# A two-layer attention and LoRA-FFN kernel on eight cores: the LoRA product in front, and own-tile maxima masked by VectorE's maximum, one a group

## The chip, the cores and the metric

The kernel runs on the 8 cores of one Trainium2 chip. Each core computes half of one batch item's output rows and exchanges nothing with the others. The metric is the device time of the slowest core in microseconds. TensorE is called PE, VectorE DVE, ScalarE ACT, GpSimd POOL and SyncE SP, as in the profile.

## The reference

Input `x` is 4 x 512 x 512 (batch, tokens, hidden). Four residual blocks follow each other, each on a layer norm without weights:

```
x = x + attention_a(norm(x))    # 32 heads of 16, 8 key groups, causal, rotary base 1e6, biases
x = x + ffn(norm(x))            # 512x512 product + bias, plus a LoRA mixture
x = x + attention_b(norm(x))    # the same shapes, rotary base 1e4, no biases
x = x + ffn(norm(x))            # the same weights as the first ffn

# ffn: probs = softmax(x @ router_w.T); ax = x @ A_w.T
#      mixed[q] = sum over e, r of ax[r] * cores[e, r, q] * probs[e]
#      result = x @ W_base.T + b_base + 2 * mixed @ B_w.T
# attention: scores = where(key <= query, q.k * scale, min); softmax over keys; times v; output product
```

## The kernel before

Tokens lie in tiles of 128 rows. Tiles 0 to 3 are the four tiles of the batch item; every core computes the first attention and the first ffn on all four, since the second attention needs the keys of all. Tiles 4 and 5 are the core's own 256 rows, for which it computes the second attention and ffn. Heads go in two halves `hf` of four key groups each.

Float32 products are made of three rounded ones: operands are split into a high part (ACT copies to fp32r) and a low part (DVE, or POOL for later weights, subtracts). The first weight matrix w1 comes in four chunks, two a half; chunks 0 and 1 serve the first half of the first product, 2 and 3 the second. ACT makes `w_hi` (L634), DVE `w_lo` (L1197).

For a softmax the kernel needs each row's maximum before the exponentials. A step "nat" makes scores with queries as rows (L865) for a block `j` of queries in one of four PSUM banks `work`. Where two groups fit into one bank, a second matmul (L874) adds the mask -1e30 from `neg_sb` or, for the own tiles, `neg_own_sb`, and DVE reduces both groups in one instruction (L1114). This is so in tile 4. Where one group fills the bank, as in tile 5, DVE adds the mask and takes the maximum in one masked-maximum instruction (L1110, mask `seen_own_sb`), which is followed by a read of its accumulator. PE turns the maxima of a half (step MT, L881), ACT negates them, SP's DMA puts them into a spare row of QT (L486), and then the scores with keys as rows (L896), their mask (L901), ACT's exponentials (L687) and the products with V (L915) follow.

The LoRA weights `cores` and `B_w` are multiplied once (step lora, L943) into `ctx_ps`, and ACT copies the product to `lora_sb` (L733). The first PV product needs that bank free. `keep_warm` (L922) issues products whose result nobody reads: WARM_START ahead of all, WARM_SECOND before the transposes of tile 1, WARM_MAXIMA ahead of each of four nat steps of tile 0.

The order on every engine is written out by hand in `ORDER` as strings of letters, one a step: c transposes of x (xT), d QKV, e rotary add, f split, g query and key transposes (QT), h nat, i MT, j scores (S), k PV, w lora, s F24, t mix, u transposes of u, v F, J the LoRA product and residual (L), A, B statistics and offset of the third norm, C to G the keys of layer 2 (xP, KV, addK, splitK, KT2), I and H a weight chunk on ACT, and on DVE or POOL or SP. Each engine runs its string in order and waits on semaphores; a bank's user waits until its last user drained it.

Of the kernel before, what the change touches and what calls it, by code (L numbers as in the profile page):

```python
# [218 lines left out]
def units_of(step):  # L219
# [7 lines left out]
    if kind == "O":  # L227
# [6 lines left out]
        "ccddddgwhhhghhihhhgicjjjdhjhjjhcdghjjhhkihdgjjhkhhjjjhijhjgmmjjhhkknnjjjhohomkihjhjhjhjhjjhjdjjjhhkgjjmkihhjjh"  # L234
        "jjhjhkkhjjjhnjnjoojhjjgkkihjjhjhrkjhjjhmjjjsjjhhjjmkknjjjhjjnoojrukkisvJurjjjvjjJjjjmkkjjjsjjCjjjCnkkDmdnoouvJ"
        "DrGdsCgvuGJDhghhChdhiDhGdhgjGhjjhhjjhijjjhhkhjhjjjhjgkihjjhjhkkjhjjmjhjjhjjhjjhjkkimjjjnnjjkkjjjojjjojjjkkjjjr"
# [1 line left out]
    "vector": spelled("vector",
        "ababIIccIIddeafedfdehhhebhhfhhhabcdhhehfcdhhhlfehfdhhhhhlmmehhlnnhhomhhhhhhfdhhlepmhhhhhfhhnnloqhphhhqrhhmlshh"
        "mnthnorpqstJrlAJBABsmCCltnmnDEopdeqFJABrDEfstFCdefJAhBhhDEChFdhehDEfFhdehhhhfhhhhhlhhhlhmhhhhmlnnopqrlmmnnopsq"  # L240
        "trJstJ"),
    "scalar": spelled("scalar",
        "IbIbccIIffgfgifwbgcijjIbjjcjgfIijfjjgjjjjijjgjjjnnjjIjifjjjjjjjjjjgjiIjjjfjjjjjnjnjjjjgqijIjjjrqjjjjIjjjjjjnsj"
        "jIjjnIjjuriqsjujrjjjjjjBBjjjsjjjCjjnCDdnuFqfrDGBdFsCgufGDgBCFdiDfGFdgGjjjjjifjjjjjjjgjijjjjjjjjjjjIIjjjijjnjjj"
        "jjnjjjjjjjqjjjjjrjjnnsqursu"),
    "gpsimd": spelled("gpsimd",
        "aadddadaeedddIIIeedppIqqIIIIpAAqDdpqADdADdDdIIpqpq"),
    "sync": spelled("sync",
        "HiiHiiHHiiHiHHHHHiJJiiiiJJJJ"),
# [20 lines left out]
def program(nc, x, w1, b1, w2, wd, bd, wf, bf, cores_t, bw_t, cos, sin, cosk, sink, ident, sel, neg, neg_own,  # L270
            eye, later, later_own, tail, tail_own, out):
    with ExitStack() as ctx:
# [484 lines left out]
        def _(pe):  # L757
# [97 lines left out]
            def natural(n, hf, j, pair):  # L855

                keys, diagonal, layer = keys_of(n, j), key_step(n), layer_of(n)
                minus = neg_own_sb if own_tile(n) else neg_sb
                last_keys = [("KT2", t) for t in range(key_tiles(n))][-SHARE:] if own_tile(n) else [("KT", n, hf)]
                units = natural_units(n, hf, j, pair)  # L860
                for unit in units:
                    gs = unit[4]
# [67 lines left out]
            for step in ORDER["tensor"]:  # L930
# [15 lines left out]
                elif kind == "nat":  # L946
                    if at == [0, 0, 0, 0]:
                        pe.wait_ge(masks_loaded, 16 * 5)
                    if at[:2] == [0, 0]:
# [50 lines left out]
                elif kind == "xP":  # L1000
# [371 lines left out]
```

## Time and profile before

| what | us |
|---|---|
| median of 3 runs (lowest, highest) | 228.49 (227.62, 229.18) |
| profiled execution: its time | 227.69 |
| its span, slowest core | 225.9 |
| spans of the 8 cores | 223.4 to 225.9 |
| busy: PE, DVE, ACT, POOL | 212.6, 159.5, 140.8, 71.2 |

The profile shows one execution on the slowest core, core 7. Times in its rows count from the span's start. PE's busy time overlaps, since matmuls are pipelined, so the busy share is an upper reading. "Idle before" names the wait that ended last.

### The profile page before, as it was taken

What the parts mean: (1) busy time and instruction counts of PE and PEld (TensorE: products, weight loads), DVE (VectorE), ACT (ScalarE), POOL (GpSimd) and SP (SyncE); (2) the same over time, 40 slices, a digit from 0 to 9 for tenths busy, and PEclk for the clock granted to TensorE, in tenths of its full rate; (3) what the DMA queues carried; (4) which work ended last, traced back from release to release, by engine and by line L of the source; (5) the groups of instructions that cost most, each with busy time, mean ns of one, the idle gap of its engine ahead of it and who ended that gap; (6) DMA issues with size and microseconds to landing.
All of it is one profiled execution on the core that took longest, in us unless ns stands there. A gap on an engine that the chain in (4) does not pass through costs nothing.

```text
span 225.9 us, 4025 instructions; the slowest of 8 cores (223.4 to 225.9 us)
## 1 busy us (share of the span) xinstructions
PE 212.6 (94%) x1374; PEld 153.8 (68%) x1374; DVE 159.5 (71%) x482; ACT 140.8 (62%) x299; POOL 71.2 (32%) x88
## 2 busy tenths in 40 slices
PE   6499989999999999999999999999999999798993
PEld 5379767876667556567669659998875665454881
DVE  1298976999979899599544645777889996234551
ACT  2462687678747586796936791397396869475140
POOL 3914618209062200266341612253220007111020
PEclk9799999999999999999999999999999999999998
DMA  5897003000500020023161000000000000100011
GB/s 128 245 225 230 3 3 96 3 1 1 192 6 3 0 74 0 0 73 99 44 176 37 25 0 3 0 0 4 1 1 6 0 1 0 51 0 1 3 44 49
DMA packets 7252, 10.32 MB, mean 46 GB/s; under 512 B 2144, under 2 KB 3760, under 8 KB 7232
## 3 DMA queue, kind: packets, MB, share of 16 engines
q1 hardware_dynamic: 7232, 10.06, 15.5%
q8 instruction: 11, 0.18, 0.3%
q14 instruction: 9, 0.07, 0.1%
HBM read 8.91 MB, written 0.52 MB: 42 GB/s over the span
## 4 chain that ended last, share of the span: by engine, by line
PE 77%; DVE 7%; DMA 6%; ACT 4%; SPq 2%; issue 2%; POOL 0%; DVEq 0%; ACTq 0%
PE scores L896 12%; PE ctx_ps L915 11%; PE work L795 10%; PE work L865 9%; PE work L812 9%; PE work L818 8%; PE work L814 8%; PE scores L901 4%; DMA probs<-in_w 4%; DVE work L1110 3%; DMA QT<-minus_max 2%; PE work L997 1%; ACT QT L609 1%; PE work L998 1%; SPq L444 1%
## 5 line engine op out<-in xcount | busy, mean ns | idle before, releaser
L687 ACT ACTIVATE probs<-scores 128x512 f32<-128x512 f32 (+1 forms) x128 | 66.2, 571 | 24.1 <-PE scores L896 12.7
L896 PE MATMUL scores<-QT,KT 128*128 128x512 f32 (+1 forms) x128 | 46.2, 428 | 1.2 <-DMA QT<-minus_max 1.2
L865 PE MATMUL work<-KT,QT 128*128 128x384 f32 (+11 forms) x144 | 42.2, 380 | 0.9 <-ACT KT L666 0.6
L1110 DVE CUSTOM_DVE_ANT_0 work<-work,seen_sb 128x288 f32<-128x288 f32 (+7 forms) x64 | 34.7, 609 | 2.9 <-PE work L865 2.7
L865 PEld LDWEIGHTS work<-KT,QT 128*128 128x128 f32 x144 | 25.5, 190 | 8.4 <-DVE rowmax L1110 2.0
L915 PE MATMUL ctx_ps<-probs,V 128*32 128x512 f32 (+1 forms) x256 | 29.9, 573 | 0.0
L525 POOL TENSOR_TENSOR rstd<-veps,neghalf 128x1 f32<-128x1 f32 x14 | 7.8, 558 | 65.7 <-DVE veps L1035 65.7
L896 PEld LDWEIGHTS scores<-QT,KT 128*128 128x128 f32 x128 | 23.5, 190 | 7.0 <-DMA QT<-minus_max 2.1
L544 POOL TENSOR_TENSOR rot<-qk,sin_sb 128x160 f32<-128x160 f32 (+1 forms) x24 | 13.8, 593 | 32.4 <-DVE qk L1056 23.3
L1114 DVE TENSOR_REDUCE rowmax<-work 128x2 f32<-128x128 f32 (+7 forms) x48 | 20.0, 464 | 2.8 <-PE work L874 2.6
L812 PE MATMUL work<-w_hi,xT_hi 128*128 128x384 f32 (+1 forms) x64 | 20.3, 334 | 0.7 <-DVE w_lo L1197 0.3
L814 PE MATMUL work<-w_lo,xT_hi 128*128 128x384 f32 (+1 forms) x64 | 18.8, 310 | 0.0
L1110 DVE CUSTOM_DVE_ANT_0 work<-work,seen_own_sb 128x320 f32<-128x320 f32 (+3 forms) x32 | 17.8, 627 | 0.0
L568 POOL TENSOR_TENSOR wd_lo<-stage,wd_hi 128x1024 fp32r<-128x1024 f32 x4 | 9.5, 2399 | 20.7 <-ACT wd_hi L634 20.7
L609 ACT ACTIVATE QT<-work 128x512 fp32r<-128x512 f32 x24 | 13.0, 598 | 3.3 <-PE work L795 3.2
L812 PEld LDWEIGHTS work<-w_hi,xT_hi 128*128 128x128 f32 x64 | 12.2, 190 | 2.8 <-issue 1.2
L617 ACT ACTIVATE xn<-x_sb,offset,rstd 128x512 f32<-128x512 f32 x12 | 9.8, 815 | 6.5 <-DVE offset L1041 6.4
L1110 DVE DVE_READ_ACCUMULATOR2_ANT rowmax<- 128x1 f32 x96 | 13.8, 143 | 0.0
L1033 DVE BATCH_NORM_STATS2 stats<-x_sb 128x6 f32<-128x512 f32 x12 | 8.3, 689 | 7.6 <-DMA x_sb<-in_x 7.4
L915 PEld LDWEIGHTS ctx_ps<-probs,V 128*32 128x32 f32 x256 | 6.1, 108 | 10.5 <-ACT probs L687 5.0
L812 PE MATMUL work<-wf_hi,fT_hi 128*128 128x268 f32 x48 | 12.6, 292 | 0.0
L901 PE MATMUL scores<-later_sb,eye_sb 128*128 128x512 bf16 x32 | 12.5, 390 | 0.0
(124 smaller groups left out, 436.7 us busy)
## 6 DMA issues: line engine op xcount, KB each, us to landing
stage<-in_w SPq DMA_DIRECT2D x6, 384.0 KB, 3.5
stage<-in_wd SPq DMA_DIRECT2D x4, 512.0 KB, 4.3
stage<-in_wf SPq DMA_DIRECT2D x2, 536.0 KB, 5.6
x_sb<-in_x SPq DMA_DIRECT2D x4, 256.0 KB, 5.8
probs<-in_w SPq DMA_DIRECT2D x2, 384.0 KB, 9.0
x_own<-x_sb SPq DMA_DIRECT2D x4, 128.0 KB, 2.7
out_x<-x_own SPq DMA_DIRECT2D x2, 256.0 KB, 2.1
b_sb<-in_b SPq DMA_DIRECT2D x1, 384.0 KB, 8.5
```

The costliest lines, as they stand in the source:

```text
L609: nc.scalar.activation(dst, src, ACT.Copy, scale=scale).then_inc(work_drained[BANK_OF[unit]], 1)
L687: nc.scalar.activation(probs[:, s % RING, lo:hi], scores[:, s % SCORE_BANKS, lo:hi], ACT.Exp).then_inc(exp_done, 1)
L795: ins = nc.tensor.transpose(dst[:, k * P:(k + 1) * P], piece, ident[:])
L812: nc.tensor.matmul(dst, turned[0][:, k, columns], weights[0][:, k, first:first + width], start=(opens and k == pieces[0]), stop=False)
L814: nc.tensor.matmul(dst, turned[0][:, k, columns], weights[1][:, k, first:first + width], start=False, stop=False)
L818: ins = nc.tensor.matmul(dst, turned[1][:, k, columns], weights[0][:, k, first:first + width], start=False, stop=(closes and k == pieces[-1]))
L865: ins = nc.tensor.matmul(bank(unit)[:, 0:len(gs) * keys], QT[:, n % QRING, q, j * P:(j + 1) * P], KT[:, layer, gs[0]:gs[-1] + 1, 0:keys], ...
L896: ins = nc.tensor.matmul(scores[:, s % SCORE_BANKS, lo:hi], KT[:, layer, g, i * P:(i + 1) * P], QT[:, n % QRING, g // 2, lo:hi], start=Tru ...
L901: ins = nc.tensor.matmul(scores[:, s % SCORE_BANKS, lo:lo + mask.shape[-1]], eye_sb[:], mask[:], start=False, stop=True)
L915: ins = nc.tensor.matmul(ctx_ps[VW * c:VW * (c + 1), lo:hi], V[:, layer, i, GH * hf + c, :], probs[:, (s + c) % RING, lo:hi], start=(i == ...
L1110: drained(nc.vector.tensor_tensor_reduce(bank(unit)[:, 0:keys], bank(unit)[:, 0:keys], seen[:, BANK - keys:BANK], 1.0, MASKED, ALU.add, AL ...
L1114: drained(nc.vector.tensor_reduce(rowmax[:, hf, e:e + len(gs), gs[0] % GH // 2, j], bank(unit)[:, 0:len(gs) * keys].rearrange("p (g k) -> ...
```

## The change

- The step lora moves from behind the first query transposes to behind the very first transposes on PE. Its two input DMAs are issued right after chunk 0. Its copy on ACT comes after seven exponentials.
- WARM_START is 14 instead of 10, WARM_SECOND 3 instead of 8; WARM_MAXIMA and its products are gone.
- In tile 4 the mask matmuls are gone. DVE masks and maximises each group by its own instruction, so two a bank. `neg_own_sb` and its DMA are gone.
- All five strings of `ORDER` are new, from the start to the middle of layer 2. The last 80 or so steps are as before.

```diff
-WARM_START, WARM_SECOND, WARM_MAXIMA = 10, 8, 2
+WARM_START, WARM_SECOND = 14, 3
...
     "tensor": spelled("tensor",
-        "ccddddgwhhhghhihhhgicjjjdhjhjjhcdghjjhhkihdgjjhkhhjjjhijhjgmmjjhhkknnjjjhohomkihjhjhjhjhjjhjdjjjhhkgjjmkihhjjh"
+        "cwcddddghhhghhihhhgicjjjdhhjjchdghjjhhkihdgjhjjkihhjjhjhjmgjhjjmnkkhnohomjjjhhkihjhjhjhdjjjhhkhjjjgjjmkihhjjjh"
...
             chunk(0)
+            sp.dma_start(cores_sb, cores_t).then_inc(lora_loaded, 16)
+            sp.dma_start(bw_sb, bw_t).then_inc(lora_loaded, 16)
             chunk(1)
...
-            sp.dma_start(cores_sb, cores_t).then_inc(lora_loaded, 16)
-            sp.dma_start(bw_sb, bw_t).then_inc(lora_loaded, 16)
             tile(2)
...
-            sp.dma_start(neg_own_sb[:], neg_own).then_inc(layer2_loaded, 16)
...
+                    full = len(gs) == 1 or own_tile(n)
                     ins = nc.tensor.matmul(bank(unit)[:, 0:len(gs) * keys], QT[:, n % QRING, q, j * P:(j + 1) * P],
-                                     KT[:, layer, gs[0]:gs[-1] + 1, 0:keys], start=True, stop=len(gs) == 1)
-                    if len(gs) == 1:
+                                     KT[:, layer, gs[0]:gs[-1] + 1, 0:keys], start=True, stop=full)
+                    if full:
                         close_unit(ins, unit)
                 for unit in units:
-                    if len(unit[4]) == 1:
+                    if len(unit[4]) == 1 or own_tile(n):
                         continue
...
-                    if at[:2] == [0, 0]:
-                        keep_warm(WARM_MAXIMA, sel_sb[:], sel_sb[:].unsqueeze(1).to_broadcast([P, BANK // P, P]))
...
-                if len(gs) == 1:
+                if len(gs) == 1 or own_tile(n):
                     seen = seen_own_sb if own_tile(n) else seen_sb
-                    drained(nc.vector.tensor_tensor_reduce(
-                        bank(unit)[:, 0:keys], bank(unit)[:, 0:keys], seen[:, BANK - keys:BANK], 1.0, MASKED, ALU.add, ALU.max,
-                        rowmax[:, hf, e, gs[0] % GH // 2, j:j + 1]), unit)
+                    for k in range(len(gs)):
+                        part = bank(unit)[:, k * keys:(k + 1) * keys]
+                        ins = nc.vector.tensor_tensor_reduce(
+                            part, part, seen[:, BANK - keys:BANK], 1.0, MASKED, ALU.add, ALU.max,
+                            rowmax[:, hf, e + k, gs[0] % GH // 2, j:j + 1])
+                    drained(ins, unit)
                     return
```

ACT at the start of the program, before: `w_hi` is the high part of a weight chunk, `xn` a normalised tile, `xT_hi` the high part of its transposes.

```order
L634 ACT_TABLE_LOAD
L634 ACTIVATE w_hi<-stage 128x2x384 [waits chunk_loaded0]
L617 ACTIVATE xn<-x_sb,offset,rstd 128x512 [waits offset_ready0]
L634 ACTIVATE w_hi<-stage 128x2x384 [waits chunk_loaded1]
L617 ACTIVATE xn<-x_sb,offset,rstd 128x512 [waits offset_ready0]
L623 ACTIVATE xT_hi<-work 128x4x128 [waits work_filled0]
L623 ACTIVATE xT_hi<-work 128x4x128 [waits work_filled1]
L634 ACTIVATE w_hi<-probs 128x2x384 [waits chunk_loaded2]
L634 ACTIVATE w_hi<-probs 128x2x384 [waits chunk_loaded3]
```

ACT at the start, of the change:

```order
L615 ACT_TABLE_LOAD
L615 ACTIVATE xn<-x_sb,offset,rstd 128x512 [waits offset_ready0]
L632 ACTIVATE w_hi<-stage 128x2x384 [waits chunk_loaded0]
L632 ACTIVATE w_hi<-stage 128x2x384 [waits chunk_loaded1]
L621 ACTIVATE xT_hi<-work 128x4x128 [waits work_filled0]
L615 ACTIVATE xn<-x_sb,offset,rstd 128x512 [waits offset_ready0]
L632 ACTIVATE w_hi<-probs 128x2x384 [waits chunk_loaded2]
L632 ACTIVATE w_hi<-probs 128x2x384 [waits chunk_loaded3]
L621 ACTIVATE xT_hi<-work 128x4x128 [waits work_filled1]
```

The first normalised tile now goes ahead of chunk 0, and chunks 2 and 3 ahead of the drain of tile 1's transposes.

DVE at the start of tile 4's maxima, before (`stats`, `offset` belong to the third norm of tile 3, `ropedk` to the keys of layer 2):

```order
L1033 BN_STATS stats<-x_sb 128x6 [waits work_drained0]
L1034 BN_AGGR mv<-stats 128x2 [waits dve_mark]
L1035 TENSOR_SCALAR veps<-mv 128x1 [waits dve_mark]
L1114 TENSOR_REDUCE rowmax<-work 128x2 [waits work_filled0]
L1114 TENSOR_REDUCE rowmax<-work 128x2 [waits work_filled1]
L1041 TENSOR_SCALAR offset<-mv,rstd 128x1 [waits rstd_ready2]
```

DVE at the same place, of the change:

```order
L1029 BN_STATS stats<-x_sb 128x6 [waits work_drained1]
L1030 BN_AGGR mv<-stats 128x2 [waits dve_mark]
L1031 TENSOR_SCALAR veps<-mv 128x1 [waits dve_mark]
L1084 TENSOR_TENSOR ropedk<-k,cosk_sb 128x128 [waits work_drained3]
L1037 TENSOR_SCALAR offset<-mv,rstd 128x1 [waits rstd_ready2]
L1108 ISA work,rowmax<-work,seen_own_sb 128x64 [waits work_filled2]
L1108 ISA rowmax 128x1
L1108 ISA work,rowmax<-work,seen_own_sb 128x64
L1108 ISA rowmax 128x1
L1108 ISA work,rowmax<-work,seen_own_sb 128x64 [waits work_filled3]
L1108 ISA rowmax 128x1
```

A bank's one reduction becomes two masked maxima, each with a read of the accumulator, and a key product's cosine step and the offset come ahead of them.

PE in layer 2, of the change, where it turns to u, the input of the LoRA mixture (before, `u` stood behind the eleven F rows that here follow it, and `k2slot` ahead of the `lora_sb` products):

```order
L793 MATMUL work<-ident_sb,u 128x128 [waits work_drained0,u_ready]
L810 MATMUL work<-wf_hi,fT_hi 128x268 [waits work_drained1]
L812 MATMUL work<-wf_lo,fT_hi 128x268
...
L816 MATMUL work<-wf_hi,fT_lo 128x268 x4
L993 MATMUL work<-lora_sb,uT 128x268 [waits work_drained0]
L994 MATMUL work<-lora_sb,uT 128x244
L793 MATMUL work<-ident_r,k2slot 128x128 [waits work_drained2,slotsk_ready]
```

The transposes of u moved ahead of the last F product of tile 3.

## Rows read from the trace of the kernel before

**Rows 1.** The page: the span and PE's busy time, its share and instructions.
```profile
span 225.9 us, 4025 instructions; the slowest of 8 cores (223.4 to 225.9 us)
...
PE 212.6 (94%) x1374; PEld 153.8 (68%) x1374; DVE 159.5 (71%) x482; ACT 140.8 (62%) x299; POOL 71.2 (32%) x88
```
**Rows 2.** The page's chain that ended last, share of the span by engine.
```profile
PE 77%; DVE 7%; DMA 6%; ACT 4%; SPq 2%; issue 2%; POOL 0%; DVEq 0%; ACTq 0%
```
**Rows 3.** Windows, core 7: length; PE, PEld, DVE, ACT, POOL busy (instructions); clock; DMA; GB/s.
```profile
8.70:12.20 3.50, 3.04 (x10) 2.58 (x11) 1.96 (x5) 1.74 (x3) 2.94 (x6) 0.52 0.86 219
...
24.00:33.00 9.00, 8.05 (x67) 5.93 (x66) 7.75 (x27) 6.70 (x17) 2.75 (x5) 1.00 0.02 4
...
30.00:155.00 125.00, 124.77 (x816) 90.19 (x817) 95.19 (x297) 87.33 (x185) 44.26 (x45) 1.00 0.13 38
156.00:169.50 13.50, 13.03 (x100) 10.60 (x98) 11.10 (x31) 9.12 (x20) 4.59 (x10) 1.00 0.01 1
169.50:189.50 20.00, 19.64 (x133) 11.76 (x131) 19.90 (x70) 14.75 (x32) 1.60 (x1) 1.00 0.01 2
```
**Rows 4.** Timeline of core 7, the start: start, duration, instruction, idle before.
```profile
1.74 4.25 PE L922 MATMUL scores<-KT 128*128 128x512 f32 x10 [1.74 <-POOL KT L511]
...
9.90 3.17 PE L922 MATMUL scores<-KT 128*128 128x512 f32 x8
...
12.91 0.60 PE L795 MATMUL work<-ident_sb,xn 128*128 128x128 f32 x4
...
15.09 0.85 ACT L634 ACTIVATE w_hi<-probs 128x768 fp32r<-128x768 f32 x1 [0.20 <-DMA probs<-in_w]
...
16.99 0.44 PE L812 MATMUL work<-w_hi,xT_hi 128*128 128x384 f32 x1
```
**Rows 5.** Timeline, the start: of core 3, then of core 5.
```profile
7.91 2.10 PE L922 MATMUL scores<-KT 128*128 128x512 f32 x8
...
14.88 1.58 ACT L634 ACTIVATE w_hi<-probs 128x768 fp32r<-128x768 f32 x2
```
**Rows 6.** Cores: span and mean granted clock.
```profile
core 3: 223.4 us, clock 1.000
```
**Rows 7.** Timeline of core 7, maxima of tiles 4 and 5, the last scores.
```profile
168.25 1.29 DVE L1114 TENSOR_REDUCE rowmax<-work 128x2 f32<-128x512 f32 x2 [0.28 <-PE work L874]
169.47 0.50 DVE L1110 CUSTOM_DVE_ANT_0 work<-work,seen_own_sb 128x320 f32<-128x320 f32 x1
...
169.88 0.53 DVE L1110 CUSTOM_DVE_ANT_0 work<-work,seen_own_sb 128x320 f32<-128x320 f32 x1
170.33 0.14 DVE L1110 DVE_READ_ACCUMULATOR2_ANT rowmax<- 128x1 f32 x1
...
177.21 0.73 DVE L1110 CUSTOM_DVE_ANT_0 work<-work,seen_own_sb 128x512 f32<-128x512 f32 x1
177.86 0.14 DVE L1110 DVE_READ_ACCUMULATOR2_ANT rowmax<- 128x1 f32 x1
...
194.93 0.96 PE L896 MATMUL scores<-QT,KT 128*128 128x512 f32 x3 [1.18 <-DMA QT<-minus_max]
```
**Rows 8.** Timeline of core 7, from the LoRA product to the second half's natural product.
```profile
23.63 1.12 PE L943 MATMUL ctx_ps<-probs 16*128 16x512 f32 x2
...
24.65 0.38 ACT L666 ACTIVATE KT<-work 64x256 fp32r<-64x256 f32 x1
...
29.27 0.38 PE L865 MATMUL work<-KT,QT 128*128 128x64 f32 x2 [0.64 <-ACT KT L666]
...
30.77 0.57 ACT L733 ACTIVATE lora_sb<-ctx_ps 128x512 f32<-128x512 f32 x1
```
**Rows 9.** Timeline of core 7: one pair of the own tile's mask products.
```profile
155.51 0.29 PE L874 MATMUL work<-neg_own_sb,sel_sb 128*128 128x128 bf16 x2
```
**Rows 10.** Timeline of core 7: u is made, and tile 4's first maxima.
```profile
150.99 0.35 DVE L1183 SCALAR_TENSOR_TENSOR u<-e,erec,f 128x128 f32<-128x128 f32 x1
...
156.00 0.48 DVE L1114 TENSOR_REDUCE rowmax<-work 128x2 f32<-128x128 f32 x2
```

More of the change, by code:

```diff
@@ L233 @@
     "tensor": spelled("tensor",
[L234 to L236 removed]
+        "cwcddddghhhghhihhhgicjjjdjhhjjchdghjjhhkihdgjhjjkihhjjhjhjmgjhjjmnkkhnohomjjjhhkihjhjhjhdjjjhhkhjjjgjjmkihhjjh"
+        "jjhjjhkhhjjjnknoojhjjgkijhhjjhjrmkkjjjhhjjsrjjhjmkkjhnjjsjhjujjjnkkiuoomvnjjjvjjJjjJjjrkkjsjCjjCjjjukkDmdnoovJ"
+        "DrGdsgCuvJGDghhhChdhiDhGdjhgGhjjjhhjjhjjhikhhkhjjjhgjjjhijjhhkkhjjmjjhjjhjhjjjhjkkimjjjnnjjkkjjjojjjojjjkkjjjr"
         "jjjjkkmmnnoosvurJsvuJ"),
     "vector": spelled("vector",
[L239 to L240 removed]
+        "abacbIIIIdcdeafedfdhhehhebhfhhhabcfdhhhcdehhhlefhdfhhhhhmlhmnefhnlhomhhhhhphdhhhlmhhhhhhhennlfoqhhhhmprlhqhsrh"
+        "mhtnsthnlompqJJAABrBnstClCmDndEoFpqJeArDEBfstdefFCJADBhhhChEhdFehDEfFhdehhhhhfhhhhlhhhlhmhhhhmnnlopqrlmmnnopsq"
         "trJstJ"),
     "scalar": spelled("scalar",
[L243 to L245 removed]
+        "bIIcbIIcffggfifbgcijbjjjjjcIIgjwfifjgjjijjjjjgjnfjjnjjjIiIjjjjjjjjgjijjjjjjjjnnfjjjjgijjjqjjjrjjjqjjrjjjIjjsjn"
+        "IsjjjjjIuiunnIjjjjjjqjjrjBjBjjjsjjjCCDudnFqfDrGFdBsgCufGDgBCdFiDfGFdjgGjjjjjfjjijjjgjjijjjIIjjjjjjjjjjjijjjjjn"
+        "njjjjjjjjjqjjjjjrjjnnsqursu"),
     "gpsimd": spelled("gpsimd",
[L247 removed]
+        "aaddddaadeddeIIdpIIeeqpqIIIIpAAqDdpqDAdADdDdIIpqpq"),
     "sync": spelled("sync",
[L249 removed]
+        "HHiiiiHHiHiiHHHiHiiHJJJJiiJJ"),
 }
@@ L600, in _ @@
                     if at[0] == 0:
-                        pool.wait_ge(layer2_loaded, 16 * 5)
+                        pool.wait_ge(layer2_loaded, 16 * 4)
                     sine_keys(*at)
@@ L873, in natural @@
                     dst = bank(unit)[:, 0:count * keys].rearrange("q (g k) -> q g k", g=count)
-                    close_unit(nc.tensor.matmul(dst[:, :, keys - diagonal:keys], sel_sb[:], minus[:, 0:count, :],
+                    close_unit(nc.tensor.matmul(dst[:, :, keys - diagonal:keys], sel_sb[:], neg_sb[:, 0:count, :],
                                                 start=False, stop=True), unit)
@@ L1004, in _ @@
                     if t == 0:
-                        pe.wait_ge(layer2_loaded, 16 * 5)
+                        pe.wait_ge(layer2_loaded, 16 * 4)
                     turn(step, columns(xn[:, 0, t % 2, :]))
@@ L1257, in _ @@
                     if at[0] == 0:
-                        dve.wait_ge(layer2_loaded, 16 * 5)
+                        dve.wait_ge(layer2_loaded, 16 * 4)
                     cosine["keys", at[0]] = cosine_keys(*at)
@@ L1308, in constants @@
         "neg": padded(natural_mask(keys_seen, query)).astype(bf16),
-        "neg_own": padded(natural_mask(keys_seen_own, query_own)).astype(bf16),
         "eye": np.eye(P, dtype=np.float32).astype(bf16),
```

4 lines of the change are left out of this document (1 added, 3 removed).

## The prediction

> **What bounds the kernel now.** I read the page first. TensorE (PE) is busy for 94% of the span and holds 77% of the chain that ended last [rows 1, 2]. A busy PE is not by itself the bound, so the question for each stretch is what ends last there. The windows split the span into four stretches.
>
> *The start, to about 17 us.* Nothing here is bound by PE work. On core 7, the slowest, the ten warm-up products run from 1.74, at 0.425 us each (4.25 us for ten of 512 columns): that is the lower clock level, 1.2 GHz. PE then idles until the first transposes. The granted clock reads 0.52 in the window from 8.7 to 12.2, and eight more warm-up products take 3.17 us from 9.90; the transposes of the second tile wait behind them until 12.91 [rows 3, 4]. ScalarE (ACT) has the copy of the third weight chunk behind the drain of those transposes, and for the fourth chunk it waits for the DMA until 15.09. The subtraction on VectorE (DVE) releases the product at 16.99 [rows 4]. On core 7 this stretch ends with a landing. On core 5 it ends with PE: both last chunks are copied there from 14.88 in one piece, without a wait for a DMA, so the data lay ready. Core 3 kept the clock at 1.00 and ran its eight warm-up products in 2.10 us [rows 5], and its span is 2.5 us shorter than that of core 7 [rows 6].
>
> *17 to 33 us.* Short waits between PE, ACT and DVE: queries and keys are transposed, ACT drains them, natural products start. 0.95 us of PE idle shows in 24:33 [rows 3].
>
> *30 to 155 us.* PE is busy 124.77 of 125 us [rows 3]. Reordered work here buys or costs tenths, since no visible idle is left to fill.
>
> *The second layer.* In 156:169.5 DVE is idle 2.40 us of 13.5, in 169.5:189.5 it is busy 19.90 of 20 [rows 3]. There its maxima stand back to back to the end of that window. Then PE turns them, SP's DMA carries them into QT, and the scores that need them start at 194.93, with PE idle 1.18 us in front of them until that DMA lands [rows 7]. So from about 169 DVE is the limit and the end follows it one to one. PE has 1.18 us of slack there.
>
> **The change part by part.**
>
> *LoRA product in front.* PE removes 1.12 us at 23.63 and gives it to the start. Where it stood it was free: the first natural product waits for ACT's key copy, which ends at 24.65 + 0.38 = 25.03 [rows 8]. In its new place it stands between the two transposes, where five of the eight half-clock warm-up products go (8 x 0.40 = 3.17 us, now 3): it replaces them and waits for nothing new if its two small inputs land with the first chunks. Its copy on ACT (0.57 us at 30.77) leaves the stretch before the first scores [rows 8]. The cover of the copy is that PV needs it only after four exponentials; if it were late, it costs its own 0.57 us. Its two DMAs move ahead of the second chunk and seven more transfers. They carry 8 + 32 KB; at the 219 GB/s of the window from 8.7 [rows 3] that is 0.18 us more before the fourth chunk lands, and nothing where the DMA queues have room. **+0.15.**
>
> *ACT's order at the start.* The third and fourth chunk no longer stand behind the drain of the second transposes. On core 7 the landing still decides (15.09): 0. On core 5 about 1 us is to be had [rows 5], but that core isn't the slowest in this execution.
>
> *Fourteen warm-up products instead of ten.* 14 x 0.425 = 5.95 us, so they end at 7.7 instead of 6.0. ACT now makes the first normalised tile before the first chunk instead of after it, so the transposes can start at once. PE no longer idles long ahead of them. That may keep the clock up as on core 3; for core 7 this shortens only what lies ahead of the landing: 0.
>
> *No warm-up among the first maxima.* Four pairs of bf16 products of 512 columns go. The first pair stood in the wait for the keys and is worth 0. The others held up the second transposes. With the query drain of hf 1 now ahead of the next split on ACT, and the rope addition behind four maxima on DVE, I step through: the second transposes start about 0.5 us sooner, as two pairs are gone in front of them (2 x 512 columns at 2.4 GHz are 0.43 us a pair), and then wait for a bank that DVE has to free; ACT's query and key copies, which this product waits for, are moved ahead by about 0.65. The first natural product of the second half then starts at 28.6 instead of 29.27 [rows 8]. That is 0.65, bounded by 0 (DVE frees no bank sooner) and 1.3 (three pairs); with the LoRA copy gone from ACT, and its place taken partly by waits, I take **-0.75** at the first scores. It is handed on from there through the PE-bound stretch unchanged.
>
> *The mask products of the own tile.* Eight pairs go. A pair is busy 0.29 us [rows 9], partly under its neighbours, so PE is relieved of at most 8 x 0.29 = 2.3 us and at least of nothing. In a stretch where DVE is the next limit it is worth nothing by itself, which is what I take.
>
> *The maxima of tile 4 on DVE.* 16 reductions of two groups become 32 masked maxima with 32 reads of the accumulator. The reductions step by 0.48 us for two of 128 elements and (169.47 - 168.25) = 1.22 for two of 512 [rows 7, 10]. The masked maximum has no row under 288 columns. With 320 columns it takes 0.45 us to the start of its read (169.88 to 170.33), with 512 it takes 0.65 (177.21 to 177.86), and the next maximum starts together with that read [rows 7]: a slope of 0.20/192 = 1.04 ns a column and 0.117 fixed. That gives 0.18, 0.25, 0.32 and 0.38 us for 64, 128, 192 and 256 columns. Four of each per step: 0.73 against 0.48, 1.53 against 1.22. The steps in between grow alike, about 0.32, so eight steps cost 8 x 0.32 = **2.6 us** of DVE. Lower bound 0.25 x 8 = 2.0. Upper bound, if a short maximum doesn't cover its read: 0.53 + 0.14 instead of 0.45 per pair [rows 7], 32 x 0.22 = 7.0 more. I take 2.6, since the law fits the two lengths.
>
> The Trainium skill, page "VectorE: DVE Perf Modes", section on the TRN2 errata, says that each VectorE instruction pays a fixed extra cost, so that many small ones pay it many times. By its table (120 cycles and the elements, at 0.96 GHz) 16 more instructions cost an estimated 2.0 us. It speaks against this edit, as the rows do.
>
> 2.6 us meets 2.40 us of idle DVE [rows 3], and not all of that is to be had. DVE waits there for ACT, POOL and PE; for PE at 168.25 it is 0.28 [rows 7]. The order moves too: the transposes of u come ahead of the last F product, right after those of the queries, while u itself is made at 150.99 + 0.35 = 151.34 [rows 10]; PE reaches that place 1.5 us of F work sooner than now, ahead of u, and I let it stall 0.6 us there. The first natural product of the tile goes behind the second query transposes, eight of 128 columns. Stepped through with the durations above, the first maximum starts near 157.2 instead of 156.0, the eighth step ends near 170.7 instead of 169.47. **+1.2.** Behind it the saturated DVE stretch is the same work, so the end moves with it. What is late next is the turn of the last maxima, then its DMA and the scores at 194.93.
>
> *The rest* (planned positions in the PE-bound stretch, weight DMAs on SP's queue, where both halves of the first wd now stand ahead of four MT transfers): hidden behind PE, 0; bound 1 us either way, from the 0.23 us idle in 30:155 and the 0.95 in 24:33 [rows 3].
>
> **Sum.** The profiled execution took 227.69 us (span 225.9 and 1.8 around it). 227.69 + 0.15 - 0.75 + 1.2 = 228.3. The median of the runs shown, 228.49, lies 0.8 above it, so the median afterwards is 229.1.
>
> **Rivals.**
> 1. *DVE's idle takes all of it.* For: 2.40 against 2.6. Against: the waits are for other engines. Then +0.2 instead of +1.2: 228.1.
> 2. *The start is worth more.* For: core 3, with the clock up from 7.5 on, ended 2.5 us sooner, and core 5 is held by PE, not by landings [rows 5, 6]. The longer warm-up would make all cores like core 3. With its 2.5 in place of 0.6: 229.1 - 1.9 = 227.2, and 226.2 together with rival 1. The page "TensorE: Matmul & The Clock Gate" of the Trainium skill, section on HAM oscillation, says that a long idle gap puts the array back to half clock and the next burst starts cold; rows 3 and 5 agree.
> 3. *Slower: short maxima don't hide their reads.* It decides from an extra (2.3 - 0.6)/32 = 0.05 us a pair. Half of the upper bound gives 229.1 + 3.5 = 232.6. For: no row under 288 columns. Against: the fixed part is the same at 320 and 512.
> 4. *The clock falls at 24 to 33 us*, where the removed products had filled PE. A half-clock stretch as core 7's (3.5 us [rows 3]) costs up to its half, 1.75: 230.9. Against: PE is busy 8.05 of 9 there, and most of that is work that stays.
> 5. *The change of order doesn't do what its numbers say*: the planned positions wait elsewhere, 1 us either way around 229.1.
>
> **How the numbers follow.** Forecast 0.40, rival 1 0.20, rival 2 0.15, rival 3 0.10, rival 4 0.07, rival 5 0.08. About 1% (2.3 us) is what a measurement of this kernel can tell from no change. Below 226.2: half of rival 2, with a little of 1 and 5, 0.11. Above 230.8: rivals 3 and most of 4, and the tail of the forecast, 0.18. Within 1%: 0.71. The range runs from rival 2 with part of 1 (226.6) to between rivals 4 and 3 (231.5). The forecast's own range is 228.0 to 230.2.
>
> **What would show it.** Right: the warm-up ends near 7.7 and the granted clock stays at 1.00 to 13 us; the first natural product of the second half of tile 0 starts between 28.4 and 29 on the core whose chunk lands at 15.1; DVE's masked maxima of 64 columns step by 0.18 us; the first maximum of 320 columns starts at about 170.1 (169.47 + 1.2 - 0.6), and DVE is busy without a gap from there; the scores that now start at 194.93 start at about 195.5. Wrong: 64-column pairs stepping by over 0.23 us; a granted clock under 1.00 between 20 and 35 us; the slowest core's fourth chunk landing over 1 us away from 15.1; PE idle showing up between 35 and 150 us; maxima of tile 5 that start before 169.

## The result and the profile after

The changed kernel takes 231.25 us (median of 4 executions, 231.19 to 231.49), the kernel before, on the same chip, 228.11 us: a ratio of 1.0133 (95% interval 1.0093 to 1.0173). The range held it, near its upper end; the likeliest case (229.1, within 1%) did not come. It was slower by over 1%, to which I had given 0.18. Executions in which the cores of one die ran at a lower clock and took some per cent longer are left out of every ratio and mean below.

| | before | after |
|---|---|---|
| profiled execution, us | 227.69 | 231.26 |
| spans of its cores, us | 223.4 to 225.9 | 227.4 to 229.1 |
| mean granted clock of its cores | 0.988 to 1.000 | 0.967 to 0.981 |
| first scores (keys as rows), mean of 8 cores, us | 32.79 | 34.52 |
| first scores to the end, median of 8 cores, us | 192.46 | 193.76 |

Of 3.0 us between these two executions, 1.7 lie ahead of the first scores, 1.3 behind. The page, against [rows 1, 2]:

```profile
span 229.1 us, 4014 instructions; the slowest of 8 cores (227.4 to 229.1 us)
...
PE 214.6 (94%) x1341; PEld 155.5 (68%) x1349; DVE 163.0 (71%) x530; ACT 140.0 (61%) x299; POOL 70.8 (31%) x88
...
PEclk9958958999999999999999999999999999999999
...
PE 75%; DVE 12%; ACT 5%; DMA 3%; issue 2%; SPq 1%; POOL 1%; DVEq 0%; ACTq 0%
```

PE executes fewer instructions and is busy 2.0 us longer, at a lower mean clock. The PEclk line has two dips to 5. The windows of core 6, the slowest, with the columns of [rows 3] (the clock is the third number from the right):

```profile
12.00:14.00 2.00, 1.27 (x6) 1.28 (x7) 2.00 (x3) 1.90 (x3) 0.47 (x1) 0.50 1.12 322
...
16.00:18.00 2.00, 2.00 (x8) 2.00 (x7) 0.19 (x2) 0.00 (x0) 0.00 (x0) 0.50 0.79 75
...
24.00:28.00 4.00, 2.53 (x26) 2.28 (x26) 3.84 (x12) 2.33 (x6) 1.50 (x2) 1.00 0.08 30
...
30.00:32.00 2.00, 1.74 (x11) 1.64 (x11) 1.95 (x9) 1.70 (x6) 0.85 (x1) 0.50 0.01 4
32.00:34.00 2.00, 2.00 (x16) 1.86 (x15) 1.73 (x7) 1.04 (x4) 0.00 (x0) 0.50 0.02 4
...
36.00:155.00 119.00, 117.97 (x753) 83.71 (x760) 90.84 (x278) 81.55 (x173) 42.92 (x44) 1.00 0.10 29
157.00:171.00 14.00, 12.95 (x95) 10.81 (x93) 12.72 (x70) 8.25 (x20) 4.27 (x10) 1.00 0.01 3
171.00:191.00 20.00, 19.70 (x122) 12.17 (x123) 19.79 (x74) 15.50 (x34) 5.03 (x3) 1.00 0.17 54
```

Two stretches at half clock (0.50, 1.2 GHz), with PE wholly busy in 16:18 and 32:34. In the kernel before the one fall lay at 8.7 to 12.2 [rows 3], where warm-up products ran and everybody waited for the weights. Between 36 and 155 PE is now idle 1.03 us (0.23 before, in 30:155). The timeline of core 6 shows what PE waits for:

```profile
8.44 0.97 PE L920 MATMUL scores<-KT 128*128 128x512 f32 x3
12.72 1.11 PE L793 MATMUL work<-ident_sb,xn 128*128 128x128 f32 x4 [3.32 <-ACT xn L615]
13.49 0.67 PE L810 MATMUL work<-w_hi,xT_hi 128*128 128x384 f32 x1
13.96 0.52 PE L812 MATMUL work<-w_lo,xT_hi 128*128 128x384 f32 x1
14.28 0.52 PE L810 MATMUL work<-w_hi,xT_hi 128*128 128x384 f32 x1
...
26.62 0.38 PE L863 MATMUL work<-KT,QT 128*128 128x64 f32 x2 [1.47 <-ACT KT L664]
...
55.56 0.27 PE L879 MATMUL work<-ident_sb,rowmax 128*16 128x128 f32 x1 [0.48 <-DVE rowmax L1113]
...
154.59 0.33 PE L793 MATMUL work<-ident_sb,u 128*128 128x128 f32 x1 [0.41 <-DVE u L1182]
...
160.19 0.27 DVE L1108 CUSTOM_DVE_ANT_0 work<-work,seen_own_sb 128x64 f32<-128x64 f32 x1
160.38 0.14 DVE L1108 DVE_READ_ACCUMULATOR2_ANT rowmax<- 128x1 f32 x1
...
173.74 0.53 DVE L1108 CUSTOM_DVE_ANT_0 work<-work,seen_own_sb 128x320 f32<-128x320 f32 x1
...
198.12 0.96 PE L894 MATMUL scores<-QT,KT 128*128 128x512 f32 x3
```

PE is idle 3.32 us ahead of the second transposes, and the products of 384 columns behind them step by 0.32 (13.96 to 14.28), where at full clock they step by 0.17 (core 4 of e3, 13.12 to 13.29). It waits 1.47 us for the keys; then two waits for DVE, at 55.56 and 154.59, that the kernel before doesn't have. A 64-column maximum steps by 0.18 to 0.19, as the pair law said. The first 320-column maximum starts at 173.74 (before 169.47), the scores that stood at 194.93 [rows 7] at 198.12.

### The profile page after: what moved, and what is told of

The parts are those of the page before. It is cut to its first block, busy times and chain, and to the rows that moved or that the text cites. A ratio compares the mean times of both kernels' runs of the same rounds, so it can differ in the third digit from the quotient of the medians.

```text
span 229.1 us, 4014 instructions; the slowest of 8 cores (227.4 to 229.1 us)
## 1 busy us (share of the span) xinstructions
PE 214.6 (94%) x1341; PEld 155.5 (68%) x1349; DVE 163.0 (71%) x530; ACT 140.0 (61%) x299; POOL 70.8 (31%) x88
## 3 DMA queue, kind: packets, MB, share of 16 engines
q1 hardware_dynamic: 7088, 10.03, 15.3%
## 4 chain that ended last, share of the span: by engine, by line
PE 75%; DVE 12%; ACT 5%; DMA 3%; issue 2%; SPq 1%; POOL 1%; DVEq 0%; ACTq 0%
PE scores L894 13%; PE ctx_ps L913 12%; PE work L863 11%; PE work L793 9%; PE work L810 8%; PE work L812 7%; PE work L816 7%; PE scores L899 4%; DVE work L1108 3%; DMA x_sb<-in_x 3%; ACT QT L607 1%; DVE stats L1029 1%; PE work L879 1%; POOL rstd L523 1%; PE work L993 1%
## 5 line engine op out<-in xcount | busy, mean ns | idle before, releaser
L685 ACT ACTIVATE probs<-scores 128x512 f32<-128x512 f32 (+1 forms) x128 | 65.2, 569 | 24.6 <-PE scores L894 13.4
L863 PE MATMUL work<-KT,QT 128*128 128x384 f32 (+11 forms) x144 | 43.2, 390 | 2.4 <-ACT KT L664 1.9
L1108 DVE CUSTOM_DVE_ANT_0 work<-work,seen_own_sb 128x64 f32<-128x64 f32 (+7 forms) x64 | 27.1, 491 | 0.2 <-PE work L863 0.2
L810 PE MATMUL work<-w_hi,xT_hi 128*128 128x384 f32 (+1 forms) x64 | 21.3, 349 | 0.3 <-ACT qk L607 0.2
L812 PE MATMUL work<-w_lo,xT_hi 128*128 128x384 f32 (+1 forms) x64 | 19.7, 324 | 0.0
L1108 DVE DVE_READ_ACCUMULATOR2_ANT rowmax<- 128x1 f32 x128 | 18.1, 141 | 0.0
L607 ACT ACTIVATE QT<-work 128x512 fp32r<-128x512 f32 x24 | 13.1, 597 | 4.7 <-PE work L793 4.5
L810 PEld LDWEIGHTS work<-w_hi,xT_hi 128*128 128x128 f32 x64 | 13.1, 204 | 2.0 <-issue 0.8
L1113 DVE TENSOR_REDUCE rowmax<-work 128x2 f32<-128x64 f32 (+7 forms) x32 | 12.9, 452 | 1.8 <-PE work L872 1.5
L638 ACT ACTIVATE qslot<-roped 128x512 fp32r<-128x512 f32 x12 | 7.6, 632 | 9.8 <-DVE roped L1064 9.8
L793 PE MATMUL work<-ident_sb,xn 128*128 128x128 f32 x56 | 9.6, 299 | 3.7 <-ACT xn L615 3.5
L913 PEld LDWEIGHTS ctx_ps<-probs,V 128*32 128x32 f32 x256 | 6.0, 108 | 10.4 <-issue 5.4
```

Source lines behind the costliest of these rows:

```text
L607: nc.scalar.activation(dst, src, ACT.Copy, scale=scale).then_inc(work_drained[BANK_OF[unit]], 1)
L685: nc.scalar.activation(probs[:, s % RING, lo:hi], scores[:, s % SCORE_BANKS, lo:hi], ACT.Exp).then_inc(exp_done, 1)
L793: ins = nc.tensor.transpose(dst[:, k * P:(k + 1) * P], piece, ident[:])
L810: nc.tensor.matmul(dst, turned[0][:, k, columns], weights[0][:, k, first:first + width], start=(opens and k == pieces[0]), stop=False)
L812: nc.tensor.matmul(dst, turned[0][:, k, columns], weights[1][:, k, first:first + width], start=False, stop=False)
L913: ins = nc.tensor.matmul(ctx_ps[VW * c:VW * (c + 1), lo:hi], V[:, layer, i, GH * hf + c, :], probs[:, (s + c) % RING, lo:hi], start=(i == ...
```

## Experiments

My theory: the clock falls twice, each time behind thin work of PE that warm-up products had filled, and costs about 2 us; layer 2 costs 1. Rivals: VectorE's maxima are all of it; or the new order is. "Mean span" is that of the eight cores over the timed executions. The sets of runs were on different chips, each with the kernel before beside it: 225.3 to 225.6 us there, 228.2 for the changed kernel, a loss of 2.7.

**Warm-up products put back into the changed kernel**: among the first maxima, between the two first transposes, and both.

```
e1:  elif kind == "nat":
+        if at[:2] == [0, 0]:
+            keep_warm(WARM_MAXIMA, sel_sb[:], sel_sb[:].unsqueeze(1).to_broadcast([P, BANK // P, P]))
-WARM_START, WARM_SECOND = 14, 3
+WARM_START, WARM_SECOND, WARM_MAXIMA = 14, 3, 2
e2:  WARM_START, WARM_SECOND = 14, 8
e3:  WARM_START, WARM_SECOND, WARM_MAXIMA = 14, 8, 2      # and the two lines of e1
e4:  WARM_START, WARM_SECOND, WARM_MAXIMA = 14, 14, 2     # the same
```

> The changed kernel with the two warm-up products per step of the first maxima put back (eight in all); nothing else. Clock theory: in the changed kernel the granted clock falls to half twice, from 11.6 to 18.5 and from 28.7 to 35.6 us on its slowest core; the second fall follows the thin PE work at 24 to 28 us, which these products fill. The second fall goes, the first stays; the first scores come about 1.5 us sooner than 35.4 and the whole is 229.5 to 230.3 us instead of 231.25. Rival (the loss is VectorE's own work in the second layer, and the start is bound by landings and hand-overs whatever the clock): the first scores are 0 to 0.6 us later, 231.3 to 231.9 us.

> The changed kernel with eight warm-up products instead of three between the two first transposes; nothing else. Clock theory: they shorten PE's idle ahead of the second transposes (9.4 to 12.7 us on the slowest core) by about 1.1 us at full clock. If that is enough to keep the clock, the first fall goes and the first V drain comes at about 16.3 instead of 17.8; the second fall, whose thin work at 24 to 28 us is still there, stays: 229.8 to 230.5 us. If the gap is still too long, nothing changes: 231.2. Rival (landings bound the start): 231.2 to 231.6 us with or without the first fall.

> Both together: the warm-up products among the first maxima back, and eight between the two first transposes. Clock theory: no fall, or only the one at 12 us; the first scores at about 33 us, and what is left against the kernel before is VectorE's work in the second layer, about 0.8 us: 228.3 to 229.5 us. Rival (VectorE alone): 231.3 to 232 us.

> As the one before, but fourteen warm-up products between the two first transposes (about 3.0 us at full clock, so the idle of 3.3 us ahead of the second transposes is filled; at half clock they would hold those transposes up by some 2 us). Clock theory: both falls gone on every core, first scores at 32.5 to 33 us, 227.8 to 228.8 us. Rival (VectorE alone): 231.3 to 233 us.

| | ratio to before | mean span | cores that fell at 11 to 20 us | at 25 to 37 us |
|---|---|---|---|---|
| changed | 1.0133 (1.0093 to 1.0173) | 228.2 | 7 of 8 | 8 |
| e1 | 1.0115 (1.0081 to 1.0148) | 228.0 | 8 | 0 |
| e2 | 1.0143 (1.0099 to 1.0187) | 228.1 | 1 | 8 |
| e3 | 1.0083 (1.0053 to 1.0113) | 227.1 | 1 | 0 |
| e4 | 1.0120 (1.0071 to 1.0169) | 227.3 | 1 | 2 |

(The last two columns are the profiled executions.) Windows of core 4, of e1, then of e2, then of e3:

```profile
13.00:18.00 5.00, 5.00 (x23) 5.00 (x22) 3.74 (x7) 2.38 (x4) 0.53 (x1) 0.66 0.99 271
...
28.00:36.00 8.00, 6.98 (x54) 5.49 (x53) 6.11 (x22) 7.53 (x18) 3.61 (x6) 1.00 0.01 3
```

```profile
13.00:18.00 5.00, 4.72 (x28) 4.40 (x27) 4.05 (x7) 2.38 (x4) 0.86 (x2) 1.00 0.76 139
...
28.00:36.00 8.00, 7.74 (x45) 6.61 (x46) 5.99 (x21) 6.68 (x17) 2.28 (x3) 0.66 0.01 4
```

```profile
13.00:18.00 5.00, 4.11 (x22) 3.47 (x22) 3.17 (x7) 2.38 (x4) 0.34 (x1) 1.00 0.98 287
...
28.00:36.00 8.00, 6.96 (x53) 5.60 (x51) 6.00 (x21) 7.54 (x18) 3.15 (x5) 1.00 0.01 4
```

Each set of warm-ups removes its own fall, as the clock theory says. Their worth I had put too high: all four medians lie above my ranges, by 0.5 to 3.1 us. One at a time they win 0.1 to 0.2 us of mean span, together 1.1, and leave 1.5. That the slowest core decides does not explain this, as the mean over the cores shows it too; in e1 and in e2 the other fall is still there on all eight cores, and why one alone is worth so little is not shown. The maxima's warm-ups also cost what they occupy: the first half's maxima take 4.10 us instead of 3.66, and the last part up to the first scores 3.93 instead of 5.11.

e4's ratio is above e3's, against my forecast, while its mean span is 0.2 us longer; the intervals overlap. In its profiled execution one core is 2.1 us behind the next: its fourth chunk landed at 16.9, and behind that wait the clock fell although fourteen warm-ups had run. e3's slowest core had a late chunk too, at 16.7. The timeline of e4's core 5 (ACT) and window:

```profile
16.92 0.85 ACT L632 ACTIVATE w_hi<-probs 128x768 fp32r<-128x768 f32 x1 [1.30 <-DMA probs<-in_w]
```

```profile
19.00:22.50 3.50, 3.50 (x12) 3.50 (x12) 2.28 (x6) 0.00 (x0) 1.25 (x2) 0.51 0.96 114
```

**The own tile's masks back on PE**, in the changed kernel as it is, and with the warm-ups of e4.

```
e5, e6:
-full = len(gs) == 1 or own_tile(n)
+full = len(gs) == 1
...                                   # the mask matmuls of the own tile again
-if len(gs) == 1 or own_tile(n):      # maxima on DVE
+if len(gs) == 1:
+sp.dma_start(neg_own_sb[:], neg_own).then_inc(layer2_loaded, 16)
e6: WARM_START, WARM_SECOND, WARM_MAXIMA = 14, 14, 2
```

> The changed kernel, but the own tile's masks are added by PE again and its maxima of tile 4 are taken by sixteen reductions over two groups, as before the change; order, LoRA in front and warm-ups as changed. Theory (of 3.1 us, about 1 is VectorE's 2.6 us of extra work in the second layer, the rest the clock at the start): 230.2 to 230.8 us, with both clock falls still there and the first maximum of 320 columns 0.8 to 1.5 us sooner than 173.74. Rival (VectorE's extra work is the whole loss): 228.2 to 229.0 us. Rival (VectorE's idle takes all of it, and what is regained ahead of the scores of the second half covers the rest): 231.0 to 231.4 us.

> The one before with the warm-up products among the first maxima back and fourteen between the first two transposes. If the two causes (clock, VectorE) are all there is, this gives back both: 226.8 to 228.2 us, at or under the kernel before, as LoRA's product and copy have gone from the stretch at 24 to 31 us. If the changed order itself costs something, it stays 0.5 us or more above the kernel before: 228.7 to 229.5 us.

e5 took 1.0143 (1.0102 to 1.0184), mean span 228.8: giving VectorE's work back gives nothing back, and the rival that it is the whole loss falls. But PE now waits about 0.4 us for ACT near 165 us, on every core of e5 and e6 and on none of the changed kernel, so the worth of the masks is not cleanly apart here. e6 took 1.0066 (1.0037 to 1.0095), mean span 226.7. The two differ in warm-ups alone, so these are worth 2.1 us here. Core 4 of e5 (a window and the wait), then of e6:

```profile
28.00:36.00 8.00, 7.51 (x46) 6.12 (x46) 5.54 (x20) 6.69 (x17) 3.53 (x6) 0.61 0.02 4
...
164.53 0.38 PE L812 MATMUL work<-w_hi,xT_hi 128*128 128x256 f32 x1 [0.40 <-ACT qk L609]
```

```profile
28.00:36.00 8.00, 6.97 (x52) 5.69 (x51) 5.99 (x21) 7.54 (x19) 2.80 (x4) 1.00 0.01 4
```

In its profiled execution no core of e6 lost the clock in the start, and it is still 0.7% above the kernel before, about 1.5 us: nearest to the forecast for a price of the order itself, though the LoRA product in front and the wait at 165 us are in it too.

**Parts of the change made alone in the kernel before.**

```
e7:  -if at[:2] == [0, 0]:
     -    keep_warm(WARM_MAXIMA, ...)
e8:  natural() and the maxima on DVE as in the change; order, start and warm-ups of before
e10: -"ccddddgwhhhg..."   +"cwcddddghhhg..."      # tensor: w is the LoRA product
     -WARM_SECOND = 8     +WARM_SECOND = 3
     ...
      chunk(0)
     +sp.dma_start(cores_sb, cores_t).then_inc(lora_loaded, 16)
     +sp.dma_start(bw_sb, bw_t).then_inc(lora_loaded, 16)
      chunk(1)
     ...                                        # the two lines gone from behind
```

> The kernel before without the eight warm-up products among its first maxima; nothing else. Clock theory: the work of PE between 24 and 28 us is as thin as in the changed kernel, save the LoRA product at 23.6, so the clock falls from about 28 on and the first scores come about 1 us later: 228.9 to 229.8 us. If the LoRA product is enough to keep the clock, 227.4 to 228.1 us. Rival (these products only held work up): 227.3 to 227.8 us.

> The kernel before with one edit of the change alone: the own tile's maxima are masked by VectorE, one instruction for each group, and PE's mask products of that tile are gone, in the order of before. Forecast by the terms of the prediction: VectorE has 2.6 us more against 2.4 us of idle of which not all is to be had, no clock fall: 0.2 to 1.2 us slower than before, 228.3 to 229.3 us. Rival (this edit is the whole loss of the change): 231.0 to 231.5 us. Rival (short maxima are hidden in waits for PE, whose mask products are gone too): 227.8 to 228.2 us.

> The kernel before with one edit of the change alone: the LoRA product between the two first transposes, its two DMAs ahead of the second weight chunk, three warm-up products behind it instead of eight. Theory (the two small DMAs in front put off the landing of the fourth chunk by 0.4 to 0.8 us, and on a slowest core by more): 0.3 to 1.0 us slower than before, 228.6 to 229.4 us. Rival by the prediction's terms (+0.15, nothing else): 228.3 to 228.6 us. Rival (the LoRA product in the wait spares PE 1.12 us at 23.6): 227.2 to 227.8 us.

e7: 1.0067 (1.0041 to 1.0093), mean span 226.7, 1.2 more than before. All eight cores fall late (from 25.3 to 31.0 us on); the last part up to the first scores takes 5.11 us instead of 3.83. Made alone, this edit costs nearly half of the loss in mean span; undone alone in the changed kernel (e1) it gives back 0.2, so the two do not add up. Core 4:

```profile
28.00:36.00 8.00, 7.49 (x44) 6.10 (x44) 5.44 (x19) 6.34 (x17) 1.78 (x3) 0.60 0.01 2
```

e8: 0.9996 (0.9964 to 1.0028), mean span 225.6. In the old order the masked maxima cost nothing that shows in the time. The pair law holds here too, and the scores that stood at 194.93 don't wait (core 3 of e8, DVE then PE):

```profile
156.22 0.27 DVE L1110 CUSTOM_DVE_ANT_0 work<-work,seen_own_sb 128x64 f32<-128x64 f32 x1
156.40 0.14 DVE L1110 DVE_READ_ACCUMULATOR2_ANT rowmax<- 128x1 f32 x1
...
194.28 0.96 PE L894 MATMUL scores<-QT,KT 128*128 128x512 f32 x3
```

e10: 1.0015 (0.9990 to 1.0040), mean span 225.7, 0.3 more than in its own set: no difference that can be told, and +0.15 stands inside the interval. Its profiled execution shows more than that. Four of its cores ran at half clock for 6.8 to 10.2 us between 8 and 18, and its first scores stand at 34.06 us (mean of the cores), where three executions with the start of before have 32.79 (before), 33.34 (e8) and 33.48 (e11). What it loses there it lacks at the end: six cores of the kernel before wait for the last DMA, none of e10. The landings differ too: over the 32 cores of four kernels with the LoRA DMAs behind (before, e7, e8, e11), the fourth chunk lands at 14.46 on average and 15.3 at the latest; over the 80 cores of the ten kernels with them in front, at 14.95 and 16.9, and 11 of these are later than 15.5. From first scores to the end e10 takes 191.4 to 191.6 us on every core, e8 191.9 to 192.1: without the wait for the last DMA the masked maxima cost 0.5 us there.

**The order behind the start.** Each engine's list is cut where both orders have issued the same steps.

```
e9:  order = changed[:cut] + before[cut:]   start and warm-ups of e4
e11: order = before[:cut] + changed[cut:]   start and warm-ups of before, masks on VectorE
     cut = first scores: tensor 19, vector 31, scalar 15, gpsimd 8, sync 0
e12: order = changed[:cut] + before[cut:]   start and warm-ups of e4
     cut = about 110 us: tensor 150, vector 107, scalar 90, gpsimd 26, sync 15
```

> The changed kernel with the warm-up products among the first maxima back and fourteen between the first two transposes (no clock fall expected), and on every engine the order of before from the first scores on (TensorE from its step 20, VectorE from 32, ScalarE from 16, GpSimd from 9, SyncE throughout). Own tile masked by VectorE, LoRA in front. Theory: the changed order behind the start costs about 1.0 us (two waits of PE that before doesn't have, 0.48 at the maxima's turn near 55 us and 0.41 at u near 154 us); they go here: 1.0 to 1.5 us less than with the same start and the changed order, from first scores to the end 192.0 to 192.5 us instead of 193.5, 228.3 to 229.3 us in all. Rival (the order behind the start is neutral, the LoRA product in front costs it): 229.8 us or more, first scores to the end still 193.5.

> The complement: the kernel before up to the first scores (ten, eight and eight warm-up products, LoRA at its old place, old order), own tile masked by VectorE, and the changed order on every engine from there (SyncE throughout). Theory (order behind the start costs 1.0): first scores to the end 193.3 to 193.7 us instead of 192.5, 229.2 to 229.8 us. Rival (order neutral, start is all): 228.0 to 228.6 us.

> The start as in the two kernels with fourteen and eight restored warm-up products, the changed order on every engine up to about 110 us (TensorE's step 150, VectorE's 107, ScalarE's 90, GpSimd's 26, SyncE's 15), the order of before from there. Own tile masked by VectorE. From first scores to the end the old order takes 192.0 us on cores whose last maxima's DMA isn't waited for, the changed order 193.7. Theory: of the 1.7 us, 0.48 is the wait of the maxima's turn near 54 us and stays here; 0.41 (u near 153 us) and the later place of tile 4's maxima (0.8) go: 192.5 us from first scores to the end, about 0.5 us more than with the old order from the first scores on, 228.9 to 229.6 us in all. Rival (the changed order costs its time before 110 us, where more than the visible wait is lost): 193.3 to 193.7 us from first scores to the end, 230 to 230.7 us in all.

e9: 1.0020 (0.9988 to 1.0052), mean span 0.3 above that of the kernel before in its set; e4, with the same start, was 1.7 above in its own: the order behind the start costs 1.4 us. From the first scores to the end, on cores with no fall and no wait for a DMA, it is 1.6 (191.9 to 192.0 against 193.5 to 193.7). Three of e9's cores still wait 1.05 to 1.29 us for the last DMA. e11, its complement, is 1.0101 (1.0067 to 1.0134), above its forecast of 229.2 to 229.8 us: 2.3 above before in mean span, where e8 is 0.1. Six of its cores wait 0.31 to 0.79 us for a DMA near 84 us. This is not the splice's doing: three cores of e4 and one of e6, which are not spliced, wait there too, though none of the changed kernel's in its profiled execution. In the changed order SP issues a weight chunk (at 78.3 us on core 3 of e4) ahead of the maxima's transfers of 80.3 and 81.0; in the old order it stands behind them (81.5 on core 3 of e8). That this makes the wait is likely, not shown. The waits of core 0 of e4, of its core 3, and PE at the turn of the maxima on core 1 of e9:

```profile
52.81 0.27 PE L879 MATMUL work<-ident_sb,rowmax 128*16 128x128 f32 x1 [0.48 <-DVE rowmax L1115]
...
151.88 0.33 PE L793 MATMUL work<-ident_sb,u 128*128 128x128 f32 x1 [0.41 <-DVE u L1184]
```

```profile
84.03 0.73 PE L894 MATMUL scores<-QT,KT 128*128 128x512 f32 x2 [0.61 <-DMA QT<-minus_max]
```

```profile
53.67 0.27 PE L879 MATMUL work<-ident_sb,rowmax 128*16 128x128 f32 x1
```

Two kernels with different orders can be compared at places up to which PE has done the same set of products. By these, e3 is 0.87 us behind e8 at 55.6 us past its first scores, still 0.85 at 104.8, 1.55 at 119.1 and 1.74 at 153.9. So the order costs 0.85 in the stretch that holds the maxima's turn (near 53 us from the span's start, 20 past the first scores; 0.48 of it shows as idle, and where the rest goes is not shown), 0.7 around u (near 152, 119 past the first scores; 0.41 shows), and 0.2 in layer 2.

e12 missed both forecasts: 1.0215 (1.0174 to 1.0256). The splice made a wait of its own, four exponentials of ACT behind the normalisation of another tile. PE and ACT of core 0, then the windows of core 0 and of core 4 behind that wait:

```profile
104.36 1.48 PE L894 MATMUL scores<-QT,KT 128*128 128x512 f32 x3 [2.12 <-ACT probs L685]
```

```profile
103.01 0.81 ACT L615 ACTIVATE xn<-x_sb,offset,rstd 128x512 f32<-128x512 f32 x1 [3.15 <-DVE offset L1039]
103.73 2.04 ACT L685 ACTIVATE probs<-scores 128x512 f32<-128x512 f32 x4
```

```profile
105.00:109.00 4.00, 4.00 (x23) 3.24 (x24) 1.60 (x6) 3.56 (x7) 3.80 (x3) 1.00 0.22 54
```

```profile
105.00:109.00 4.00, 4.00 (x16) 3.42 (x16) 0.00 (x0) 2.82 (x6) 4.00 (x3) 0.57 0.17 15
```

Four of eight cores lost the clock behind 2.12 us of idle in the middle of the program. Behind that wait nothing more is lost against e9 (3.49 to 3.63 us of lag to 157 us), and ahead of it stand the same 0.85. As a test of where the order costs, it agrees with the comparison above; its own total says nothing.

No version beats the kernel before; e8, e9 and e10 cannot be told from it.

## Where the prediction was right and where it was wrong

The range held the result and the likeliest case did not. That the range held is in part luck: its upper end was stretched towards rival 3, short maxima that do not hide their reads, and that did not happen. What did happen was rival 4 and two terms put at nothing.

- **The fourteen warm-up products and the thinner warm-up behind them, put at 0,** failed. The granted clock was to stay at 1.00 to 13 us; it falls between 11.3 and 13.1 us on seven cores. The fourteen end between 6.5 and 8.0, the last three between 9.3 and 10.4, but the second transposes wait for a tile whose normalisation starts at 11.0 to 12.3, no sooner than before. With three warm-ups there and not eight, PE idles 1.9 to 3.3 us, and on core 7 the half-clock stretch covers 11.3 to 18.1 and the first products. Products to first natural product: 12.65 us (median of the cores) instead of 11.62, 1.0 us. Fourteen against ten was not tried alone.
- **"-0.75, no warm-up among the first maxima"** failed by sign. The step itself happened: the first half's maxima take 3.66 us instead of 4.10, and the second half's first natural product starts at 28.28 on core 5, which had kept the clock to there, and at 28.85 on core 0, whose chunk landed at 15.16 (core 4, 15.05: 30.07). But the clock then falls, which was a sign of being wrong and came on all eight cores, and the rest takes 5.11 instead of 3.83, 1.3 us more. That is rival 4, which I gave 0.07 because "most of that is work that stays". A mean of 8.05 busy of 9 said nothing about the part from 24 to 28, now busy 2.53 of 4 and wholly busy before:

```profile
24.00:28.00 4.00, 4.00 (x33) 2.56 (x31) 3.60 (x13) 2.46 (x7) 2.75 (x5) 1.00 0.02 4
```

- **Rival 4's** place was right, its price (1.75) somewhat above the 1.3 measured.
- **Rival 2** is seen in single cores: the changed kernel's four executions on eight cores are 32; two of them kept the clock at 1.000 and took 225.5 and 226.1 us, the 18 with a mean clock under 0.972 took 228.9 on average. What the theory of a better start promised was there, on two cores in 32.
- **The landing** of the fourth chunk was not what held the slowest core: on core 6 it came at 13.5, over 1 us from 15.1, another of the signs of being wrong.
- **+0.15, the LoRA product in front**: e10 measures +0.3, within 0.6 either way, so the size stands. Its inside was other than forecast: the landing is 0.5 us later, not 0.18, and in the one profiled execution the first scores are 0.7 to 1.3 us later, made good by a wait at the end that did not come. That is luck.
- **+1.2, layer 2**: its parts were 2.6 us of maxima on 2.4 of idle, and a stall at u. The stall: 0.6 forecast, 0.41 idle and 0.7 in all. The maxima: the pair law holds (0.18, 0.25, 0.32 and 0.38 for 64 to 256 columns), DVE's idle took nearly all (rival 1), 0.5 remains in the old order. Counted from the first scores, the first 320-column maximum starts 2.0 us later, 1.1 without the 0.85 of the next point: the sum came near, its parts were shifted.
- **"The rest: 0"** was mis-sized: 0.85 in the stretch with a turn of maxima near 53 us. I had read that stretch as wholly busy, hence free of order; it is wholly busy because the old order had no wait in it. PE idle between 35 and 150 us, a sign of being wrong, came.
- **"PE has 1.18 us of slack"** is not one number: six of eight cores of the kernel before wait 0.87 to 1.40 us there, two don't wait. Of the old order's other profiled executions e7, e8 and e10 have the wait on no core and e9 on three of eight, so it comes and goes without a change of the order, and that the changed kernel lacks it is not shown to be worth anything.

By these: first scores +1.7, order +1.75, masks +0.3 (0.2 in the new order, 0.5 in the old), last wait -0.8 on average: 2.95, where the two profiled executions are 3.0 apart. The first and the last of these hang on one execution of the kernel before. Against e8 and e11, which have its start, the first scores are 1.0 to 1.2 later, and against e7, e8 and e10 the last wait is worth nothing: then the sum is about 3.1 as well. Of the two readings the record decides for neither.

## What to carry to other kernels

A warm-up product that looks free, or even in the way, may be what holds the clock for the next stretch: before one is taken out, look at what PE does in the stretch around it, not at a mean over a longer one, and price the next stretch at a lower clock. A fall that lies in a wait cost nothing that shows (before and e8: nine cores with one ended at 225.3 us on average, seven without at 225.1); on real work it cost 1.3 of the 5.1 us up to the first scores, and on eight cores the slowest decides. And a stretch in which PE is busy throughout is not indifferent to order: two steps put ahead of their inputs opened waits here that nothing later returned.

## What was not expected of the hardware

- The fall is decided core by core: the same program with the same 2.12 us of idle kept the clock on four cores and lost it on four (e12). By the Trainium skill's "TensorE: Matmul & The Clock Gate", section on HAM oscillation, a long idle gap brings the array back to half clock. The gap ahead of the second transposes agrees: the seven cores of the changed kernel with 2.3 to 3.3 us of it lost the clock, the one with 1.9 kept it.
- In the profiled executions each fall of the start lasted about 3.4, 6.8 or 10.2 us, although PE was wholly busy in it (windows 16:18 and 32:34).
- Masked maxima of 64 columns out of PSUM step by 0.18 to 0.19 us, with the accumulator's read hidden under the next: no extra price for short ones.
